# Side work after, instead of before, the scores and attention matmuls of a chunk, in a transformer layer

**Trace summary.** The page is one execution under the profiler, slowest core; times in us unless marked ns, Lnnn a source line. Parts: engine busy times, 40 slices in busy tenths (PEclk is TensorE's granted clock), DMA queues, the critical chain, the costliest instruction groups (busy, mean ns, idle before and its releaser), DMA issues.

```text
span 3898.8 us, 35633 instructions; the slowest of 8 cores (3877.7 to 3898.8 us)
## 1 busy us (share of the span) xinstructions
PE 3396.7 (87%) x14708; PEld 1386.2 (36%) x14708; DVE 479.1 (12%) x453; ACT 805.7 (21%) x741; POOL 151.3 (4%) x290
## 2 busy tenths in 40 slices
PE   2377888888877488899999999998889999999999
PEld 0122222222232133344444444443334444444444
DVE  0522222222142402100000000000210000000000
ACT  1014676666801120000000000002000000000000
POOL 0000000000000011000000000001100000000000
PEclk9589899899868699999999999999999999999999
DMA  6000000001014144444444444464444444444446
GB/s 152 0 1 1 1 1 1 1 1 22 1 43 135 22 62 61 72 76 76 77 76 75 76 77 77 85 140 63 61 69 76 76 76 76 76 76 77 77 74 145
DMA packets 49614, 237.47 MB, mean 61 GB/s; under 512 B 7777, under 2 KB 7842, under 8 KB 28338
## 3 DMA queue, kind: packets, MB, share of 16 engines
q0 software_dynamic: 40176, 193.04, 29.8%
q1 hardware_dynamic: 9282, 42.15, 3.1%
HBM read 411.19 MB, written 16.78 MB: 110 GB/s over the span
## 4 chain that ended last, share of the span: by engine, by line
PE 60%; DMA 4%; issue 1%; ACT 1%; DVE 0%; POOLq 0%; DVEq 0%; ACTq 0%
PE ps_f L1021 60%; DMA wb<-w 4%; ACT hbufA L1041 1%; DMA wb<-h 0%; DVE hbufB L1057 0%; DVE ostg L1068 0%; ACT hbufB L1041 0%; POOLq L991 0%; ACTq L1037 0%; DVEq L1055 0%; DVEq L1054 0%; DVEq L1067 0%; DVEq L1065 0%
## 5 line engine op out<-in xcount | busy, mean ns | idle before, releaser
L1021 PE MATMUL ps_f<-hbufB,wb 128*128 128x512 bf16 x5120 | 1109.6, 380 | 14.3 <-DMA wb<-h 11.4
L1021 PE MATMUL ps_f<-hbufA,wb 128*128 128x512 bf16 x4096 | 884.4, 379 | 2.9 <-ACT hbufA L1041 2.9
L1021 PEld LDWEIGHTS ps_f<-hbufB,wb 128*128 128x128 bf16 x5120 | 501.6, 98 | 622.3 <-issue 21.4
L727 ACT ACTIVATE pbuf<-ps_sc,cneg 128x1024 bf16<-128x1024 f32 x512 | 531.3, 1132 | 274.7 <-PE ps_sc L434 272.9
L1021 PEld LDWEIGHTS ps_f<-hbufA,wb 128*128 128x128 bf16 x4096 | 400.6, 98 | 486.7 <-issue 3.9
L1021 PE MATMUL ps_f<-act_bf,wb 128*128 128x512 bf16 x2048 | 458.2, 381 | 130.2 <-DMA wb<-w 53.3
L1021 PEld LDWEIGHTS ps_f<-act_bf,wb 128*128 128x128 bf16 x2048 | 195.0, 98 | 394.4 <-issue 178.4
L454 PE MATMUL ps_aE<-pbuf,vt_sb 128*65 128x512 bf16 x512 | 223.7, 437 | 87.5 <-DVE q_sb L711 85.5
L1068 DVE SCALAR_TENSOR_TENSOR ostg<-ps_f,s_sb,x2rb 128x1024 f32<-128x1024 f32 x16 | 20.5, 1284 | 1991.0 <-PE ps_f L1021 1928.0
L1041 ACT ACTIVATE hbufB<-ps_f,sh_sb 128x1024 bf16<-128x1024 f32 x64 | 71.4, 1116 | 815.9 <-PE ps_f L1021 815.9
L434 PE MATMUL ps_sc<-q_sb,k_sb 64*128 64x512 bf16 x1024 | 215.9, 413 | 25.0 <-ACT pbuf L727 9.9
(11 more groups left out here) (93 smaller groups left out, 1041.4 us busy)
## 6 DMA issues: line engine op xcount, KB each, us to landing
wb<-h POOLq DMA_DIRECT2D x128, 1024.0 KB, 9.0
wb<-w POOLq DMA_DIRECT2D x128, 256.0 KB, 4.0
wb<-w POOLq DMA_DIRECT2D x16, 1024.0 KB, 9.6
xrb<-xst SPq DMA_DIRECT2D x8, 1024.0 KB, 4.7
x2hbm<-x2buf SPq DMA_DIRECT2D x8, 1024.0 KB, 15.3
x2rb<-x2hbm SPq DMA_DIRECT2D x16, 512.0 KB, 9.6
out_fm<-ostg SPq DMA_DIRECT2D x16, 512.0 KB, 8.9
wqld<-wq POOLq DMA_DIRECT2D x1, 2048.0 KB, 16.4
```

What stands on the lines that cost most here:

```text
L727: sc.activation(pbuf[:, (c % 4) * 1024:(c % 4) * 1024 + 1024], ps_sc[:, (c % 2) * 1024:(c % 2) * 1024 + 1024], AF.Exp, bias=cneg[:, j:j + ...
L1021: ins = t.matmul(ps_f[:, (i % 2) * 1024 + nn * 512:(i % 2) * 1024 + (nn + 1) * 512], wb[i % 2][:, k * 128:(k + 1) * 128], rhs[:, k * rstri ...
```

**Starting point.**

| what | value |
|---|---|
| timed runs | 3896.57 us and 4395.41 us |
| profiled execution, slowest core's time | 3900.38 us |
| its span, core 1 | 3898.8 us |
| PE / ACT / DVE busy | 3396.7 / 805.7 / 479.1 us |
| mean granted TensorE clock, core 1 | 0.943 |
| exponentials (L727, 512 of them) | 531.3 us busy, 274.7 us idle before them |

**Task.**

```python
q = jnp.einsum('bsd,hde->bhse', x, wq) + bq      # k, v alike
scores = jax.nn.softmax(jnp.einsum('bhse,bhte->bhst', q, k) * scale, axis=-1)
att = jnp.einsum('bhst,bhte->bhse', scores, v)
x = x + att_heads @ wo.T + bo
x = x + ffn(layernorm(x))     # silu(w1)*w2, gelu(h1), gelu(h2), w3
```

**Patch.** In each chunk, the loop over the side work moves from ahead of the scores and value matmuls to behind them. The order inside the side work, its chunks, and the order on every other engine stay.

```diff
                             for c in range(TC):
+                                emit_scores(t, I, c)
+                                if c <= 1 and I >= 1:
+                                    emit_att(t, I - 1, TC - 2 + c)
+                                if c >= 2:
+                                    emit_att(t, I, c - 2)
                                 for item in side.get(c, ()):
                                     kind = item[0]
                                     if kind == "v":
...
                                     else:
                                         emit_crep_T(t, item[1])
-                                emit_scores(t, I, c)
-                                if c <= 1 and I >= 1:
-                                    emit_att(t, I - 1, TC - 2 + c)
-                                if c >= 2:
-                                    emit_att(t, I, c - 2)
```

**After the run.** Run time went down by 0.67%.

The changed kernel took 3869.8 us (median of 19 executions) against 3905.3 us (of 18) for the kernel before, in the same series. Executions in which the cores of a die were disturbed stand in these two medians and are left out of everything that follows. The ratio is then 0.9933, with a 95% interval of 0.9906 to 0.9961: 0.7% faster, with all times but one on each side at 3865.6 to 3869.8 us after and 3894.7 to 3899.6 us before.

A forecast was written before the change was run, and what follows sets the result against it. Attention was taken as bound by ScalarE in quarters without projections, by TensorE's stream in those with them. 14 norm boundaries at likeliest 1.8 us gain some 25 us, from 3896.6 to 3872 us, range 3842 to 3897 us.

The forecast's parts named there:

- The mechanism: Boundaries into 14 norm quarters: first norm runs inside TensorE's wait, scores precede second norm; 0.77 to 2.37 us each.
- The second norm: Between released value product and scores; scores first gives back 1.78 us a boundary, of which 1.01 us may return.
- The return: One chunk after the boundary, the second norm's own 1.01 us may come back, as low-clocked TensorE has no slack.
- The first norm: Ahead of the last value products; moved into the 3.12 us wait, it lets copies start up to 0.59 us earlier.
- Projections and value chunks: In quarters with projections TensorE's own stream is the bound; the same matmuls reordered fill the same time, no gain.
- the rest: Broadcasts in quarter 3 and a shorter wait for the projections' copies: at most a few us.
- One reading behind this term: At every boundary TensorE stands 3.12 us until VectorE has emptied the accumulators, 85.5 us in all; that chain stays.
- The likeliest gain per boundary: At each of 14 boundaries into norm quarters, 1.8 us within 0.77 to 2.37 us; some 25 us together.
- The rival: After each of 31 boundaries TensorE stays longer at low clock: about 1.5 us each, 47 us, ending near 3944 us.

**Why the prediction was right.**

The forecast was 3872 us, 25 us less than 3896.6 us, all of it from the 14 boundaries into quarters with norms; measured were 3869.8 us, a ratio of 0.9933 (0.9906 to 0.9961), and 28.9 us less in the attention stage (875.9 to 847.0 us), which held nearly the whole gain. Of these, 23.3 us lie in the 14 quarters with norms and 5.6 us outside, where the forecast had at most a few more. The mechanism was right; that the sum came out so near is in part luck, as the paragraph on what it lacked shows.

**The main cause.** At such a boundary TensorE has stood still for VectorE's copies, and ScalarE is out of work. Before the change the first thing that TensorE did after the released value product was to wait for a reduction and run the second norm; only then came the scores that ScalarE needed. Now the scores come first. With the clock of TensorE held at full by extra matmuls in the standstill, in both orders, a quarter with norms took 20.4 us in the old order and 19.2 us in the new one: 1.25 us each, 17.5 us in 14, and the whole stage differed by 20.8 us. These 20.8 us are the part of the gain that owes nothing to the clock.

**The second norm** was said to stop delaying the scores, worth 1.78 us up front, of which up to 1.01 us would return a chunk later. Right: moved alone it shortened the stage by 16.6 us, 13.3 us of it in the quarters with norms, so 0.95 to 1.19 us a boundary, between the bounds of 0.77 and 1.78 us. The return was seen too: ScalarE idled 4.67 us before, and 3.03 us and then another 1.14 us after. With the clock held at full the return was 0.28 us only. With these norms at chunk 8 instead of 3, and nothing filled, the stage was 8.6 us shorter still, an unknown part of it by a clock that was low for 10.5 us less.

**The first norm** was said to vanish into the wait for the copies, up to 0.59 us each. Right: moved alone it gave 6.9 us, 0.49 us a boundary; TensorE's standstill fell from 3.12 to 2.60 us.

**Projections and value chunks** were said to give nothing, as TensorE's own stream bounds those quarters, and the rest a few microseconds. Right: with everything but the norms moved the stage was 3.1 us shorter, less than the cores of that run differ from each other. With the whole change, a quarter 3 and the quarter 0 with projections behind it took 0.49 us less together (mean of six such boundaries). One reading behind this term was wrong: that TensorE stands 3.12 us for the copies at every boundary. In quarter 0 of pairs 1 to 6 it stood 1.78 us for them and, on core 1 in pair 6, 1.27 us before that for ScalarE; after the change it stood 3.12 us for the copies, and the sum hardly moved.

**The likeliest gain per boundary** was given as 1.8 us; in pairs 1 to 6 the quarters with norms became 1.96 and 1.62 us shorter, a mean of 1.79 us, and over all 14 it was 23.3 / 14 = 1.66 us. At equal clock it is 1.25 us, so the order alone was put too high.

**What the sum lacked.** It used the low clock only as a price for the norm that comes back, and took it as unchanged otherwise. But the time that TensorE spent at 1.2 GHz, its lower level, fell from 144 to 107 us in the stage. The runs with the standstill filled part the two: filling took 24.9 us off the old order and 16.8 us (847.0 to 830.2 us) off the new one, so some 24.9 - 16.8 = 8 us of the 28.9 us came because less of the clock's cost was left. In the forecast a gain by the clock had no term, and the order had 25 us where the stage shows 20.8 us: the one error made up for the other. The price of the low clock itself can be read from ScalarE's rows of the old order, in the timeline of core 1 (start, duration, operation, and in brackets the idle time before it); there exponentials start 1.53 us apart behind a boundary, where 14 of them in a row took 14.20 us, 1.01 us each, at full clock:

```profile
956.40 1.12 ACT L727 ACTIVATE pbuf<-ps_sc,cneg 128x1024 bf16<-128x1024 f32 x1 [0.42 <-PE ps_sc L434]
957.93 1.12 ACT L727 ACTIVATE pbuf<-ps_sc,cneg 128x1024 bf16<-128x1024 f32 x1 [0.42 <-PE ps_sc L434]
959.47 13.26 ACT L727 ACTIVATE pbuf<-ps_sc,cneg 128x1024 bf16<-128x1024 f32 x13 [0.42 <-PE ps_sc L434]
```

That is (1.53 - 1.01) / 1.53 = 0.34 us lost for each microsecond at the low clock; filling the old order's standstills took away 144 - 64 = 80 us at the low clock for 24.9 us of time, 0.31 us each. In the new order it took away 107 - 65 = 42 us for 16.8 us, 0.40 us each. The Trainium skill (TensorE: Matmul & The Clock Gate, "HAM oscillation — how this bites in real kernels") prices such time at half of it, 1 - 1.2/2.4. By that page of the Trainium skill 80 us would give 40 us, an estimate; the measured 24.9 us is less, and decides. At full clock ScalarE sets the pace here, back to back at 1.01 us a chunk, so TensorE's doubled speed isn't all gained.

**The rival** of the forecast, that the new order would leave TensorE at the low clock longer and cost up to 47 us, had the wrong sign: the time at the low clock fell from 144 to 107 us, and it rose in none of the variants (142 us at the most, with everything but the norms moved).

**What stays open.** The three parts moved alone give 26.6 us of 28.9 us; where the remaining 2.3 us come from, no run tells, and they are less than the spread of the cores. How a gain divides into order and clock is known for the whole change only: no part moved alone was run with the standstill filled. Nor was it tried why the granted clock stays at 1.00 through some quarters 1 of the changed kernel (900.40 to 919.49 us on core 1) and is 0.92 in the quarter 2 behind.

**What to carry to other kernels.**

When an in-order engine comes back from a standstill, the first instruction it issues should be the one that feeds the starved engine; work that itself waits for something goes behind it, or into the standstill. Here that was worth 1.25 us at a boundary with the clock held equal. Moving side work where its own engine is the bound mostly relabels time: the projections and value chunks, the bulk of what moved, gave about 3 us of 29. And TensorE's standstill cost twice here, once as the wait and again at the low clock behind it, so price both before deciding which to attack.

**What the runs showed of the hardware.**

A few microseconds without matmuls were dearer than expected. The kernel before stood 3.12 us at a boundary, and the matmuls behind ran at half the clock; seven extra pairs of matmuls in that gap (1.69 us of work that nobody needs) kept the granted clock at 1.00 in the 14 quarters where they stood (all but 0.9 us of them) and made the stage 24.9 us shorter, 1.8 us for each of 14 boundaries, nearly as much as the change itself; in time the kernel took 0.9934 of before. Extra matmuls and the new order together gave 45.7 us of stage and a time of 3860.5 us, 0.9894 of the kernel before: some 41 us, since the untouched feed-forward block was a few microseconds longer in that execution.
